# A decoder layer's recurrence: the state scaled in its PSUM bank, and the sums of the read-out spread evenly

### What is the reference?

```python
def step(S, xs):
    r_t, w_t, k_t, v_t, a_t, b_t = xs
    sa = jnp.einsum('bhij,bhj->bhi', S, a_t)
    S = S * jnp.exp(w_t)[:, :, None, :] + sa[..., None] * b_t[:, :, None, :] + v_t[..., None] * k_t[:, :, None, :]
    o_t = jnp.einsum('bhij,bhj->bhi', S, r_t)
    return (S, o_t)
S0 = jnp.zeros((Bn, Hn, Dn, Dn), r.dtype)
_, o = jax.lax.scan(step, S0, xs)
```

### Which lines change?

At k = 0 VectorE multiplies the state and writes the result into the same bank, after a wait for its own read-out; the tile `kept`, the semaphore `kept_in` and TensorE's copy back are gone, and x is added to what VectorE wrote. PART now has two j in each of the eight steps, beginning with j = 14 and 15 at k = 0, which belong to the block that was summed during the block before; the others follow at k = 1 to 7. After the last step the two sums left over of the last but one block are made.

```diff
-        kept = sb("sc_kept", [P, 2, W])
...
                                 read((r - 1) % RING, h).then_inc(prod_ok[h], 1)
                                 if k == 0:
-                                    dve.tensor_tensor(wide(kept[:, h]), wide(state[h][:]), by_j(coef[:, slot(r, W_)]),
+                                    dve.wait_ge(prod_ok[h], t)
+                                    dve.tensor_tensor(wide(state[h][:]), wide(state[h][:]), by_j(coef[:, slot(r, W_)]),
                                                       ALU.mult).then_inc(kept_ok[h], 1)
...
-                PART = [[]] + [[range(j, j + 1), range(j + 1, j + 2)] for j in range(0, 8, 2)] + [
-                    [range(8, 10), range(10, 11)], [range(11, 13), range(13, 14)], [range(14, 15), range(15, 16)]]
+                PART = [[range(j, j + 1), range(j + 1, j + 2)] for j in (14, 0, 2, 4, 6, 8, 10, 12)]
...
                     pe.wait_ge(prod_ok[h], t)
                     if k == 0:
                         pe.wait_ge(kept_ok[h], at(pe, i * 2 + s))
-                        pe.sem_inc(passed, 1)
-                        quarters(state[h], kept[:, h], ident, False, True).then_inc(kept_in[h], 1)
-                        pe.wait_ge(kept_in[h], at(pe, i * 2 + s))
                     pe.wait_ge(x_ok[h], t)
...
-                            sums = PART[k] if not (first and s == 0) else []
+                            sums = PART[k] if not (first and (s == 0 or k == 0)) else []
+                            summed = s if k == 0 else 1 - s
...
                             add_x(0, t, i, s, k)
                             if sums:
-                                sum_r(1 - s, sums[0])
+                                sum_r(summed, sums[0])
                             add_z(0, t)
                             add_x(1, t, i, s, k)
                             if sums:
-                                sum_r(1 - s, sums[1])
+                                sum_r(summed, sums[1])
 
                 pairs(pe, steps)
                 add_z(1, T - 1)
+                sum_r(0, range(14, D))
```

More of the change, by code:

```diff
@@ L718, in scan @@
         ld, stored = both("ld"), both("stored")
-        a_ok, prod_ok, u_ok, kept_ok, kept_in, z_ok, x0_ok, x_ok, x_in, s_ok = (
-            both(n) for n in "a prod u kept kept_in z x0 x x_in s".split())
+        a_ok, prod_ok, u_ok, kept_ok, z_ok, x0_ok, x_ok, x_in, s_ok = (
+            both(n) for n in "a prod u kept z x0 x x_in s".split())
         prep_ok, o_m, o_ok, passed = sem("c_prep"), sem("c_o_m"), sem("c_o"), sem("c_passed")
```

### What does the profiler show before the change?

One profiled execution on the slowest core, in us unless ns is written; L12 is line 12 of the kernel. 1 busy time (PEld: TensorE's weight loads), 2 busy tenths in 40 slices (PEclk: granted clock), 3 DMA queues, 4 the chain that ended last, 5 costly groups with the idle time before them and its releaser, 6 DMA issues. The chain is left out here.

```text
span 3391.0 us, 56459 instructions
## 1 busy us (share of the span) xinstructions
PE 3044.8 (90%) x16590; PEld 1689.9 (50%) x16591; DVE 2327.4 (69%) x4582; ACT 976.8 (29%) x2134; POOL 1949.1 (57%) x1967
## 2 busy tenths in 40 slices
PE   7999968999999999999949999999959999999992
PEld 6777742333333333333326666666636666666661
DVE  5888868888888888888739999999833222222326
ACT  5777740000000000000026556665621111111111
POOL 4555559888888888898724555555522222222220
PEclk9999989999999999999969999999969999999996
DMA  3555551121112112111142333333222222332326
GB/s 113 173 173 170 167 166 47 50 71 49 49 53 74 49 49 66 54 49 49 35 122 69 115 114 105 107 96 100 94 89 45 45 45 45 45 46 44 46 45 206
DMA packets 287091, 282.68 MB, mean 83 GB/s; under 512 B 73536, under 2 KB 260416, under 8 KB 282944
## 3 DMA queue, kind: packets, MB, share of 16 engines
q1 hardware_dynamic: 239552, 222.13, 21.9%
q0 software_dynamic: 25728, 34.75, 6.0%
q10 hardware_dynamic: 21760, 25.17, 2.2%
HBM read 153.64 MB, written 128.33 MB: 83 GB/s over the span
## 5 line engine op out<-in xcount | busy, mean ns | idle before, releaser
L863 PE MATMUL sc_state<-sc_z,nident 64*64 64x512 f32 x2040 | 546.9, 604 | 90.9 <-POOL sc_z L807 72.4
L807 POOL TENSOR_TENSOR sc_z<-sc_u,sc_coef 128x512 f32<-128x512 f32 x510 | 538.0, 1055 | 128.3 <-DVE sc_u L848 128.3
L863 PE MATMUL sc_state<-sc_x,ident 64*64 64x512 f32 x2048 | 553.3, 610 | 30.2 <-POOL sc_x L786 20.9
L1810 POOL DMA_INDIRECT x_d<-e_y,e_to x136 | 212.0, 1559 | 598.7 <-ACT e_y L1791 577.0
L786 POOL TENSOR_TENSOR sc_x<-sc_kv 128x512 f32<-128x512 f32 x512 | 540.0, 1055 | 13.0 <-DMA sc_kv<-kv_d 13.0
L863 PE MATMUL sc_o_p<-sc_r_prod,ident 64*64 64x512 f32 x2048 | 524.8, 589 | 0.8 <-issue 0.8
L841 DVE TENSOR_TENSOR sc_prod<-sc_state,sc_coef 128x512 f32<-128x512 f32 x510 | 352.2, 691 | 212.1 <-PE sc_state L863 197.5
L1825 DVE COPY e_h_t<-e_ht_p 128x512 f32<-128x512 f32 x136 | 94.1, 692 | 418.3 <-PE e_ht_p L1756 418.3
L863 PEld LDWEIGHTS sc_state<-sc_z,nident 64*64 64x64 f32 x2040 | 124.6, 131 | 488.1 <-issue 487.5
L933 ACT COPY sc_o<-sc_o_p 128x256 f32<-128x256 f32 x64 | 20.7, 375 | 1203.5 <-PE sc_o_p L863 1203.5
L825 DVE TENSOR_TENSOR sc_r_prod<-sc_state,sc_coef 128x512 f32<-128x512 f32 x512 | 348.8, 681 | 1.7 <-PE sc_state L863 1.7
(11 more groups left out here) (245 smaller groups left out, 5361.0 us busy)
## 6 DMA issues: line engine op xcount, KB each, us to landing
coef_d<-coef SPq DMA_DIRECT2D x64, 512.0 KB, 3.5
sc_coef<-coef_d SPq DMA_DIRECT2D x32, 1024.0 KB, 5.1
e_x<-xs_d SPq DMA_DIRECT2D x136, 128.0 KB, 2.0
kv_d<-coef SPq DMA_DIRECT2D x64, 256.0 KB, 4.3
sc_kv<-kv_d SPq DMA_DIRECT2D x64, 256.0 KB, 5.9
bg_in<-bg_d SPq DMA_DIRECT2D x32, 512.0 KB, 3.8
m_send_row<-x_d SPq DMA_DIRECT2D x64, 256.0 KB, 3.0
x_in<-in_x_dram SPq DMA_DIRECT2D x32, 256.0 KB, 4.1
```

What stands on the lines that cost most here:

```text
L807: pool.tensor_tensor(wide(z[:, h]), by_i(u[:, :, h]), by_j(coef[:, slot(r, B_)]), ALU.mult).then_inc(z_ok[h], 1)
L863: last = pe.matmul(dst[to * HP:(to + 1) * HP], weights[rows, row * HP:(row + 1) * HP], src[rows], start=start, stop=stop, skip_group_check ...
L1810: pool.indirect_dma_start(x2_d, bass.IndirectOffsetOnAxis(to[:, m, 0:1], 0), y[:, s], None, compute_op=ALU.add).then_inc(added, 16)
```

### How fast was the old version?

| what | value |
|---|---|
| time, median of 3 runs (lowest to highest) | 3392.93 us (3389.73 to 3396.79) |
| the profiled execution: its time, its span | 3392.78 us, 3391.0 us |
| mean granted TensorE clock | 0.971 of full speed |
| PE busy | 3044.8 us (90%) |
| DVE busy | 2327.4 us (69%) |
| POOL busy | 1949.1 us (57%) |
| ACT busy | 976.8 us (29%) |

### Did it help?

Run time went down by 1.1%.

The changed kernel took 3356.38 us (median of four runs; 3353.06 to 3358.77), the kernel before 3391.33 us in the same comparison: a ratio of 0.9894, 95% interval 0.9877 to 0.9912, or 35 us less. The granted clock is 0.971 of full speed in both profiles.

A forecast was written before the change was run, and what follows sets the result against it. The loop of VectorE, GpSimd and TensorE was taken to bound the recurrence; 0.6 us gained in a block's first steps, 0.7 us with the even sums, times 31 gave 22 us less: 3371 us, range 3354 to 3387.

The forecast's parts named there:

- the loop VectorE, GpSimd, TensorE: In the recurrence, three engines hand each half round; ordinary step 4.27 us, GpSimd needing 4.22 us of it.
- The first step in place: First half's step at k = 0: 5.0 us instead of 5.55, as TensorE's 1.07 us copy goes.
- VectorE's wait for its own read-out: Before the in-place product at a block's first step: a new wait adding about 0.13 us.
- What the second half gains in its first step: Second half at k = 0, queued behind the first on TensorE: gains about 1.3 us; with the late wait about 1.0.
- the late wait: VectorE's second step waits for sums 14 and 15, so the first half starts it some 0.4 us later than before.
- The first steps of a block: Both halves followed on from a block's first step, late wait included: an estimated 0.6 us gained.
- The even sums: Two sums in each step of a block: raise the estimated gain from 0.6 to 0.7 us in a block.
- the two steps with three sums: Two steps of each block, 4.48 us against 4.27: some 0.2 us goes in each, at most 0.4 us.
- The way to the other side: Bank write slower than 0.68 us, late wait shifting the first half for good: 0.44 us lost per boundary, 3407 us; slower 0.07.

### Why was the prediction right, and where it was too small?

**The main cause** of the 35 us is the product in the bank. With it alone, and the sums as they were, the kernel took 3355.7 us against 3396.8 us: a block of eight steps went from 37.24 to 35.93 us, and 31 x 1.31 = 41 us, as 31 of the 32 blocks begin with the scaled state. What is gone is TensorE's copy of the scaled state back into the bank, 1.07 us, and what had to wait for it, x and then z. The first half's first step fell from 5.55 to 5.04 us. The second half's fell from 6.42 to 4.99 us, since its copy stood in TensorE's queue behind the first half's z. In the kernel before:

```profile
1016.75 0.68 DVE L845 TENSOR_TENSOR sc_kept<-sc_state,sc_coef 128x512 f32<-128x512 f32 x1
...
1017.60 1.07 PE L863 MATMUL sc_state<-sc_z,nident 64*64 64x512 f32 x4
...
1018.48 1.05 PE L863 MATMUL sc_state<-sc_kept,ident 64*64 64x512 f32 x4
```

The second half's scaled state was written at 1016.75 + 0.68 = 1017.43, and TensorE began to copy it 1.05 us later.

**What bounds the kernel there.** The prediction named the loop VectorE, GpSimd, TensorE, with an ordinary step of 4.27 us and GpSimd at 4.22 us. The loop held: GpSimd's operations stayed at 1055 ns, the steps away from the block's ends at 4.28 us, and GpSimd's waits for u fell from 125.1 to 90.8 us in nearly the same number of steps. The operations didn't get faster; a wait went. GpSimd's share was put too high: its operations start 1.01 to 1.02 us apart and overlap a little, so in the changed kernel one step of 1017.69 - 1013.41 = 4.28 us holds 4.10 us of GpSimd's work and a wait of 0.18 us for u. An ordinary step ends with the way of one half round the loop, and GpSimd is not quite full.

**The first step in place.** It was to take 5.0 us for the first half, with 0.13 us for VectorE's wait for its own read-out. With the product in place alone it took 5.04 us; the product in place starts 0.72 us after the read-out, where others follow after 0.61, so 0.11 us. The prediction had named no row for its 0.13 us. The number was right, but the prediction reached it as one way round the loop, and it had left out that VectorE fills this step by itself: with the product in place alone its eight operations run without a pause for 5.03 us, from 997.86 to 1002.89, and the state was ready at 1002.82. That the two come out so close is luck of these sizes.

**What the second half gains in its first step.** The prediction said about 1.3 us without the late wait, and about 1.0 us with it. It was 1.43 us with the product alone (6.42 to 4.99) and 1.20 us in the changed kernel (6.42 to 5.22).

**The late wait.** VectorE was to wait in the second step for the last sum, so that the first half came some 0.4 us later than before: it came 0.39 us later (5.94 for 5.55 us), with 0.82 us of idle time in front of it that ended with the sum. The price was shown by placing both late sums behind the first half's x: the idle time was gone and the kernel took 3344.4 us, 0.46 us less in a block than the changed kernel. That is less than the idle time: the first half's first two steps got 0.68 us shorter, and its sixth got 0.22 us longer.

**The size.** The prediction added up 0.7 us in a block, 22 us; it was 1.17 us, 35 us, inside the range but 1.6 times the forecast. Both terms of the sum were too small. The first steps of a block, followed on through both halves, were to gain 0.6 us; by the runs the product in place and the late wait together gave 1.31 - 0.46 = 0.85 us. The even sums were to add 0.1 us; they gave 0.32 us, the difference between the product in place alone (35.93 us) and the kernel that has both without the late wait (35.61 us).

Read by the halves, the first was 0.62 us ahead by its fourth step, but that near agreement with 0.6 is partly chance, as the second half was about 0.95 us ahead there; the rest of the block then gave 0.55 us in the first half and about 0.20 us in the second.

The prediction allowed at most 0.4 us for the two steps with three sums and then counted only 0.1, for no measured reason. The 0.4 itself was read from the step at k = 6 alone (4.48 us). The step at k = 5 took 4.82 us before, 0.54 us above an ordinary one, as the scaling of the next block's coefficients falls into it too. In the first half the steps at k = 5 and 6 fell by 0.36 and 0.19 us. The sums alone account for 0.14 us of the fall at k = 5 (4.82 to 4.68, with the halves 2.25 us apart before and after). The other 0.22 us (4.68 to 4.46) came with halves that stand 2.03 us apart, which puts GpSimd's gap of 0.18 us where the scaling can use it; this link is read from the traces and was not tested by itself.

The ledger of a block, in one order of the steps: product in place -1.31, even sums -0.32, late wait +0.46, together -1.17 us. So the even sums with their wait added nothing here (3356.4 us with, 3355.7 us without; the ratios to the kernel before, 0.9894 with 0.9877 to 0.9912 and 0.9884 with 0.9868 to 0.9901, overlap).

**The way to the other side.** The prediction named a slow write into the bank and a late wait that shifts the loop for good, 3407 us. The write took 699 ns in place of 682, nothing to speak of, and the first half's 0.39 us was more than made good by its second step (4.28 us for 5.07). But the late wait is a real danger: with the even sums alone, and the copy through TensorE kept, it was 2.91 us in each block, and the kernel took 3415.3 us, slower than before by a ratio of 1.0057 (1.0041 to 1.0074). In the changed kernel the wait is only 0.82 us, since the product in place shortened what stands in front of the last sum.

What the product in place leans on is stated by the Trainium skill, "PSUM — Partial Sum Buffer", section "The four PSUM rules": the bit that makes a matmul accumulate is changed by TensorE alone, so x is added to what VectorE wrote. The trace shows only the order, x's matmul at 999.12, 0.14 us after VectorE's write ends (998.28 + 0.70).

### What carries over to other kernels?

Where a value in PSUM is only scaled, scale it there: the round trip took TensorE 1.07 us for each half, and the block got 1.31 us shorter without it, as x and z had waited behind it and the other half's copy had stood in the queue behind them. Before work is moved from full steps to an empty one, ask what waits for the end of that work: here its last piece did better in the first gap of TensorE's queue than behind a wait for the other half, by 0.46 us in a block. Follow a pipeline of two halves through a whole period, to where both halves give the same sum; the distance between them decides whose gap takes up a later delay.

### What did the runs show of the hardware?

- VectorE multiplying 128 x 512 float32 from a PSUM bank into the same bank took 699 ns, into SBUF 682 ns: 17 ns more.
- A wait of VectorE for its own instruction just before costs little: 0.72 us from start to start instead of 0.61 us (997.56 to 998.28, and 996.95 to 997.56).
- GpSimd's operations on 128 x 512 float32 last 1055 ns each and start 1.01 to 1.02 us apart, so a sum of durations overstates what it needs.
- Matmuls of x (which cross from one half of the partitions to the other) and of a sum (which don't) start 0.02 us apart, at 999.12 and 999.14 us, and run side by side, while one kind's next pair starts 0.43 to 0.48 us later (999.57 and 999.62, 1002.15 after 1001.72), at a mean granted clock of 0.971. The Trainium skill, "TensorEngine Tiling (Array Packing)", section "Key Properties", says that different tiles can work in parallel, and the trace agrees. z and the sums are of one kind, and a third sum in front of z delays it, by 0.31 - 0.15 = 0.16 us in the step shown.
